# Expert stage of a graph-attention and mixture-of-experts kernel: 71 blocks of 128 rows instead of 39 blocks of 256

### Which function is being tuned?

```python
x = x + gnn(layernorm(x), adj)                    # x: 4096 x 256; masked attention, adj 4096 x 4096
xf = layernorm(x)
gate_logits = xf @ gate_w.T                       # 8 experts
weights, indices = top_k(gate_logits, 2); weights = softmax(weights)
combine = zeros(N, E) with weights added at indices
for e in range(8):                                # D = 256, H = 768
    h = silu(xf @ w1[e].T) * (xf @ w3[e].T)
    y = h @ w2[e].T
    out = out + combine[:, e:e + 1] * y
x = x + out
```

### What does the change do?

The block becomes 128 rows, so the stage has 71 blocks. A unit of ScalarE's and VectorE's work stays 256 wide, but is now two chunks of the middle layer of one block: 3 units a block. `first` moves 128 columns for each weight load, in 24 matmuls a unit; `second` still moves 256 columns, 6 matmuls a unit. There are three `ps_y` accumulators in place of two that were used together. The next block's transposes are issued in unit 1 of 3 (before: in chunk 3 of 6), the copies to `xs_t` stand behind unit 2 of 3 (before: chunk 4 of 6). `second` still lags by two units. Row buffers, padding writes and the zero fill of `ys_d` follow the new block size.

```diff
-TB = 256
+TB = 128
...
+    HU = 2
+    UNITS = HC // HU
+    UW = HU * TB
+    assert UNITS == BU and TBT == 1
     PASSES = NB // BU
+    REST = NB - BU * PASSES
     S2_LAG = 2
-    AHEAD = 3
+    AHEAD = 1
...
-        ps_ab = [pb(f"ps_ab{i}", [P, 2, TB]) for i in range(BU)]
-        ps_y = [pb(f"ps_y{i}", [P, 512]) for i in range(TBT)]
+        ps_ab = [pb(f"ps_ab{i}", [P, 2, UW]) for i in range(BU)]
+        ps_y = [pb(f"ps_y{i}", [P, 512]) for i in range(BU)]
...
+            def first(n, b, u, e):
+
+                if not is_first(b):
+                    pe.wait_ge(s_hid, b * UNITS + u - BU + 1)
+                for j in range(HU):
+                    for i in range(2):
+                        terms = [(c, a, w) for c in range(DC) for w, a in TERMS]
+                        for m, (c, a, w) in enumerate(terms):
+                            at = c * H + (u * HU + j) * P
+                            last = pe.matmul(ps_ab[u][:, i, j * TB:(j + 1) * TB],
+                                             w_all[w][:, bass.ds(e, 1), i, at:at + P].rearrange("p e n -> p (e n)"),
+                                             xs_t[a][:, n % BU, c, :], start=(m == 0), stop=(m == len(terms) - 1))
                 last.then_inc(s_ab, 1)
...
+            def second(n, b, u, e):
+
+                if u == 0 and not (isinstance(b, int) and b < BU):
+                    pe.wait_ge(s_y, b - BU + 1)
+                if u == 0:
                     pe.wait_ge(s_ready_2, e + 1)
-                pe.wait_ge(s_hhi, k + 1)
-                pe.wait_ge(s_hlo, k + 1)
-                for q in range(TBT):
+                pe.wait_ge(s_hhi, b * UNITS + u + 1)
+                pe.wait_ge(s_hlo, b * UNITS + u + 1)
+                for j in range(HU):
+                    hc = u * HU + j
                     for a, w in TERMS:
-                        last = pe.matmul(ps_y[q][:, 0:D], h_w[a][:, hc % BU, q * P:(q + 1) * P],
+                        last = pe.matmul(ps_y[n % BU][:, 0:D], h_w[a][:, u, j * TB:(j + 1) * TB],
...
+                for u in range(UNITS):
+                    first(n, b, u, e)
+                    if u == AHEAD and not is_last(b):
                         held[n + 1] = expert(b + 1)
-                    if hc >= S2_LAG:
-                        second(b, hc - S2_LAG, e)
+                    if u >= S2_LAG:
+                        second(n, b, u - S2_LAG, e)
                     elif not is_first(b):
-                        second(b - 1, HC - S2_LAG + hc, e_before)
-                    if hc == AHEAD and not is_last(b):
+                        second(n - 1, b - 1, UNITS - S2_LAG + u, e_before)
+                    if u == AHEAD and not is_last(b):
                         pe.wait_ge(s_xr[(n + 1) % BU], (it + (n + 1) // BU) * 16 + 16)
                         transposes(n + 1, b + 1)
...
+                for u in range(UNITS):
+                    if u == S2_LAG and not is_first(b):
+                        y_out(n - 1, b - 1)
+                    silu(b, u)
+                    if u >= 1:
+                        high(b, u - 1)
                     elif not is_first(b):
-                        high(b - 1, HC - 1)
-                    if hc == AHEAD + 1 and not is_last(b):
+                        high(b - 1, UNITS - 1)
+                    if u == AHEAD + 1 and not is_last(b):
                         x_high(b + 1, n + 1)
...
+                for u in range(UNITS):
+                    hidden(b, u)
+                    if u >= 1:
+                        low(b, u - 1)
                     elif not is_first(b):
-                        low(b - 1, HC - 1)
-                    if hc == AHEAD + 1 and not is_last(b):
+                        low(b - 1, UNITS - 1)
+                    if u == AHEAD + 1 and not is_last(b):
                         x_low(b + 1, n + 1)
```

More of the change, by code:

```diff
@@ L114, in attention @@
     ROUND = 1.5 * 2.0 ** 23
-    FILLS = 6
+    FILL = 12
     ctx = ExitStack()
@@ L361, in _ @@
             sp.wait_ge(s_const, FILLED)
[L362 to L365, removed]
+            fill = ys_d.rearrange("(a p) d -> p a d", p=P)
+            for i in range(0, NB, FILL):
+                n = min(FILL, NB - i)
+                sp.dma_start(fill[:, i:i + n, :], zero[:, :].bitcast(fp32)[:, None, :]
+                             .to_broadcast([P, n, D])).then_inc(s_fill, 16)
             def one_pass(it):
@@ L405, in _ @@
             sp.wait_ge(s_pad, 16 * E)
-            sp.wait_ge(s_fill, 16 * FILLS)
+            sp.wait_ge(s_fill, 16 * (-(-NB // FILL)))
         @block.gpsimd
@@ L1091, in experts @@
     BU = 3
-    assert NB % BU == 0 and HC % BU == 0
+    HU = 2
+    UNITS = HC // HU
+    UW = HU * TB
+    assert UNITS == BU and TBT == 1
     PASSES = NB // BU
+    REST = NB - BU * PASSES
     S2_LAG = 2
-    AHEAD = 3
+    AHEAD = 1
     PIECES = 3 * E
@@ L1117, in sem @@
             return ctx.enter_context(nc.semaphore(name))
-        ps_ab = [pb(f"ps_ab{i}", [P, 2, TB]) for i in range(BU)]
-        ps_y = [pb(f"ps_y{i}", [P, 512]) for i in range(TBT)]
+        ps_ab = [pb(f"ps_ab{i}", [P, 2, UW]) for i in range(BU)]
+        ps_y = [pb(f"ps_y{i}", [P, 512]) for i in range(BU)]
         ps_t = [pb(f"ps_t{i}", [P, 512]) for i in range(2)]
         w_all = [sb(f"w_{h}", [P, E, 3, DC * H], fp16) for h in ("hi", "lo")]
-        x_rows = sb("x_rows", [P, BU, TBT, ROW], fp16)
+        x_rows = sb("x_rows", [P, BU, ROW], fp16)
         xs_t = [sb(f"xs_t_{h}", [P, BU, DC, TB], fp16) for h in ("hi", "lo")]
[L1127 to L1130, removed]
+        act_a = sb("act_a", [P, BU, UW], fp32)
+        hid = sb("hid", [P, BU, UW], fp32)
+        h_w = [sb(f"h_{h}", [P, BU, UW], fp16) for h in ("hi", "lo")]
+        y_sb = sb("y_sb", [P, D], fp32)
         stage, ident16, y_at, mix, eid, row0, limits = (
@@ L1189, in passes @@
                 step(n, 0)
-            with eng.Fori(1, PASSES - 1) as it:
+            with eng.Fori(1, PASSES) as it:
                 for n in range(BU):
                     step(n, it)
-            for n in range(BU):
-                step(n, PASSES - 1)
+            for n in range(REST):
+                step(n, PASSES)
         def is_first(b):
@@ L1212, in step @@
                 at = sp.value_load(row0[0:1, bass.ds(b, 1)], min_val=0, max_val=E * REGION - TB)
-                src = xs_d[bass.ds(at, TB), :].rearrange("(q p) r -> p q r", p=P)
+                src = xs_d[bass.ds(at, TB), :]
                 sp.compute_val(src.offset * 2)
@@ L1216, in step @@
                     sp.wait_ge(s_tps, b - BU + 1)
-                sp.dma_start(x_rows[:, n, :, :], src).then_inc(s_xr[n], 16)
+                sp.dma_start(x_rows[:, n, :], src).then_inc(s_xr[n], 16)
             passes(sp, step)
@@ L1308, in transposes @@
                     for c in range(DC):
-                        for q in range(TBT):
-                            at = c * TB + q * P
-                            last = pe.transpose(dst[:, at:at + P],
-                                                x_rows[:, n % BU, q, h * D + c * P:h * D + (c + 1) * P], ident16[:, :])
+                        last = pe.transpose(dst[:, c * TB:(c + 1) * TB],
+                                            x_rows[:, n % BU, h * D + c * P:h * D + (c + 1) * P], ident16[:, :])
@@ L1313, in transposes @@
                 last.then_inc(s_tps, 1)
[L1315 to L1325, removed]
-                last.then_inc(s_ab, 1)
@@ L1328, in second @@
[L1328 to L1333, removed]
+            def first(n, b, u, e):
[9 more added lines that the diff above has]
+                                             xs_t[a][:, n % BU, c, :], start=(m == 0), stop=(m == len(terms) - 1))
+                last.then_inc(s_ab, 1)
@@ L1342, in second @@
                                          stop=(hc == HC - 1 and (a, w) == TERMS[-1]))
-                last.then_inc(s_y_ps if hc == HC - 1 else s_h_used, 1)
+                last.then_inc(s_y_ps if u == UNITS - 1 else s_h_used, 1)
             def expert(b):
@@ L1361, in step @@
                 pe.wait_ge(s_txlo, b + 1)
-                for hc in range(HC):
-                    first(n, b, hc, e)
-                    if hc == AHEAD and not is_last(b):
+                for u in range(UNITS):
+                    first(n, b, u, e)
+                    if u == AHEAD and not is_last(b):
                         held[n + 1] = expert(b + 1)
-                    if hc >= S2_LAG:
-                        second(b, hc - S2_LAG, e)
+                    if u >= S2_LAG:
+                        second(n, b, u - S2_LAG, e)
                     elif not is_first(b):
-                        second(b - 1, HC - S2_LAG + hc, e_before)
-                    if hc == AHEAD and not is_last(b):
+                        second(n - 1, b - 1, UNITS - S2_LAG + u, e_before)
+                    if u == AHEAD and not is_last(b):
                         pe.wait_ge(s_xr[(n + 1) % BU], (it + (n + 1) // BU) * 16 + 16)
@@ L1377, in _ @@
```

(64 more changed lines are left out.)

### Where does the old version spend its time?

How to read it: one execution, slowest core, us unless ns; L and a number is a source line. 1 busy time by engine, 2 the same in 40 slices (tenths; PEclk the granted TensorE clock), 3 DMA queues, 4 the chain that set the end, 5 groups by cost and what they waited for, 6 DMA issues and landing times. The chain is left out here.

```text
span 1412.3 us, 33365 instructions
## 1 busy us (share of the span) xinstructions
PE 1263.7 (89%) x11620; PEld 1097.2 (78%) x11621; DVE 1028.7 (73%) x1785; ACT 698.6 (49%) x1090; POOL 406.9 (29%) x316
## 2 busy tenths in 40 slices
PE   2899999999999989999999827888899999999990
PEld 1788888878878878788888715766688888888880
DVE  5789999999989979989999847777633333333444
ACT  2746656655656556556665612333244444444432
POOL 3400020122012202220223338999700000002787
PEclk7999999999999999999999968999999999999996
DMA  9510011030021210300201234444211111112735
GB/s 321 186 38 24 16 54 46 23 91 31 9 84 31 66 34 24 91 27 13 83 31 31 91 101 161 142 124 145 75 43 37 45 45 45 37 45 85 227 90 179
DMA packets 99616, 108.40 MB, mean 77 GB/s; under 512 B 6144, under 2 KB 91392, under 8 KB 99520
## 3 DMA queue, kind: packets, MB, share of 16 engines
q1 hardware_dynamic: 77776, 60.84, 14.1%
q0 software_dynamic: 10048, 34.87, 7.8%
q10 hardware_dynamic: 11696, 11.27, 2.4%
HBM read 67.64 MB, written 39.32 MB: 76 GB/s over the span
## 5 line engine op out<-in xcount | busy, mean ns | idle before, releaser
L573 PE MATMUL ps_scores<-qT_hi,kT_hi 128*128 128x256 f16 x1024 | 281.6, 275 | 13.4 <-issue 13.4
L1470 DVE SCALAR_TENSOR_TENSOR hid<-act_a,ps_ab 128x256 f32<-128x256 f32 x234 | 98.4, 421 | 260.0 <-ACT act_a L1405 256.8
L600 PE MATMUL ps_out<-val_hi,p_hi 128*128 128x257 f16 x1024 | 282.1, 276 | 5.6 <-DVE x_io L869 4.1
L573 PE MATMUL ps_scores<-qT_hi,kT_lo 128*128 128x256 f16 x1024 | 282.0, 275 | 0.0
L573 PE MATMUL ps_scores<-qT_lo,kT_hi 128*128 128x256 f16 x1024 | 281.7, 275 | 0.0
L600 PE MATMUL ps_out<-val_hi,p_lo 128*128 128x257 f16 x1024 | 279.8, 273 | 0.0
L600 PE MATMUL ps_out<-val_lo,p_hi 128*128 128x256 f16 x1024 | 278.4, 272 | 0.0
L1323 PE MATMUL ps_ab<-xs_t_hi,w_hi 128*128 128x256 f16 x936 | 257.4, 275 | 3.2 <-DVE xs_t_lo L1461 2.6
L1323 PE MATMUL ps_ab<-xs_t_lo,w_hi 128*128 128x256 f16 x936 | 257.3, 275 | 0.0
L1323 PE MATMUL ps_ab<-xs_t_hi,w_lo 128*128 128x256 f16 x936 | 257.3, 275 | 0.0
L1405 ACT ACTIVATE act_a<-ps_ab 128x256 f32<-128x256 f32 x234 | 89.6, 383 | 313.5 <-PE ps_ab L1323 313.5
(11 more groups left out here) (202 smaller groups left out, 2292.2 us busy)
## 6 DMA issues: line engine op xcount, KB each, us to landing
stage<-in_adj SPq DMA_DIRECT2D x64, 256.0 KB, 5.8
stage<-in_w_t POOLq DMA_DIRECT2D x21, 768.0 KB, 5.0
ys_d<-zero SPq DMA_DIRECT2D x6, 1664.0 KB, 14.2
x_rows<-xs_d SPq DMA_DIRECT2D x39, 256.0 KB, 2.7
ys_d<-y_sb ACTq DMA_DIRECT2D x39, 256.0 KB, 2.1
t_sb<-in_x SPq DMA_DIRECT2D x8, 512.0 KB, 8.2
x_io<-in_x SPq DMA_DIRECT2D x16, 256.0 KB, 2.8
x_d<-x_io SPq DMA_DIRECT2D x16, 256.0 KB, 2.1
```

The source lines that it names most:

```text
L573: last = pe.matmul(ps_s[n % 2][:, s, :], kT[a][:, c, kt * P:(kt + 1) * P], q_t[w][:, r, c, :], start=(i == 0), stop=(i == len(terms) - 1))
L600: last = pe.matmul(ps_o[q][:, 0:width], (p_hi, p_lo)[a][:, slot, s * QB + q * P:s * QB + (q + 1) * P], val[w][:, kt, 0:width], start=(g == ...
L1470: dve.scalar_tensor_tensor(hid[:, hc % BU, :], act_a[:, hc % BU, :], H_SCALE, ps_ab[hc % BU][:, 1, :], ALU.mult, ALU.mult).then_inc(s_hid, 1)
```

### How fast was the old version?

| | us |
|---|---|
| median of 3 runs | 1405.38 |
| lowest, highest | 1403.93, 1407.71 |
| span of the profiled execution | 1412.3 |
| PE busy in the span | 1263.7 (89%) |
| DVE busy | 1028.7 (73%) |
| ACT busy | 698.6 (49%) |
| POOL busy | 406.9 (29%) |

### Faster or slower?

The edit cost 15.5% of the run time.

| | before | after |
|---|---|---|
| median, us | 1405.29 (4 runs) | 1621.99 (4 runs) |
| lowest to highest, us | 1403.93 to 1407.71 | 1620.29 to 1626.12 |
| ratio after to before | | 1.1545, 95% interval 1.1527 to 1.1564 |
| span of the profiled execution, us | 1412.3 | 1619.3 |
| PE busy, us | 1263.7 | 1352.5 |

The change costs 217 us; 33 us had been forecast. First the page after: the summary, the slices of PE and of the granted clock, and the two groups of `first` and `second` with their idle time.

The account below looks back on a forecast made before the run. TensorE was taken to set the pace: 1000 + 44 x 7.2 = 1317 us for the store, against 1293, is 24 us later; with 6 to 12 us for dynamic addresses, +33 us. Predicted 1438 us, 8 times in 10 between 1408 and 1472.

Parts of the forecast that it names:

- 33 us had been forecast: Whole kernel: store 24 us later plus 6 to 12 us for dynamic weight addresses, taken as +33 us.
- TensorE sets the pace, and the blocks set the end: Expert stage: TensorE's last chain runs through matmuls to the y store at 1293 us, then about 119 us.
- 119 us behind the 60th y store: Kernel's end: gathers and sums after the y store take about 119 us, which the change leaves alone.
- The 60th store: Last gathers wait for an estimated 60 new blocks: 1000 + 44 x 7.2 = 1317 us, against 1293 before.
- A 128-column matmul costs 56 ns: TensorE's `first`: 72 matmuls a block counted at 56 ns, the time of a 128-column transpose with weight load.
- 2 to 4 ns: `first`: possible extra per 128-column matmul over the transposes for dynamic weight addresses, giving 6 to 12 us.
- Each block stalls 0.9 to 1.0 us for the late copies: Block boundary: xs_t copies end some 1.65 us after `first`, with 0.76 us of `second` between; blocks take 7.2 us.
- 71 blocks of 6.2 us without stalls: TensorE in the expert stage: 71 blocks, 441 us, against 39 old ones, 485 us; saves over 40 us.
- The forecast of 1438 us: Whole kernel's time after the change; 8 times in 10 between 1408 and 1472 us, slower by over 0.3% 0.85.
- `h_lo` at 1.52 us delays blocks to 8.3 us while GpSimd splits weights: Until about 1000 us, h_lo takes 1.52 us instead of 0.42, ahead of the xs_t copy: blocks 8.3 us or more.
- 16 or 17 blocks had been forecast: Expert stage: some 16 or 17 blocks done by 1000 us, at 8.3 us or more each.

### Why was the prediction wrong: a matmul's price without its address?

The main cause of the 217 us is the address arithmetic in TensorE's instruction stream. A block of 128 rows has as many register operations for the weight addresses of `first` as one of 256 rows, 48, because the expert is known only at run time. With 71 blocks in place of 39 the stream has 1.8 times as many of them, and each stands beside half the time of matmuls. For one unit of `first`, before, 8 register operations stand beside 12 matmuls of 256 columns, 1.31 us; after, 16 beside 24 matmuls of 128 columns, which would take 1.34 us and took 1.61 to 1.93. With the weight addresses fixed and nothing else changed the kernel took 1432.6 us, 189 less than the 1622.0 with them, and the block fell from 10.15 to 7.37 us. Less than half of these 2.78 us, 1.33, lay inside `first`; 1.71 us were holes between `first` and `second`, and the wait at the boundary grew by 0.30 us. ("Unit" is a stretch of 256 columns of work for ScalarE and VectorE; all times in the table run from start to start.)

| kernel | register operations in a unit of `first` | its matmuls at 56 ns (wide ones at 109 ns) | its 24 narrow (12 wide) matmuls take |
|---|---|---|---|
| before, 256 columns | 8 | 1.31 us | 1.31 us |
| before, cut to 2 x 128 columns | 8 | 1.34 us | 1.34 us |
| after | 16 | 1.34 us | 1.61 to 1.93 us |
| after, w_lo fixed | 8 | 1.34 us | 1.34 to 1.35 us |
| after, all fixed | 0 | 1.34 us | 1.34 to 1.35 us |

Point by point:

- "TensorE sets the pace, and the blocks set the end" was right. But the end was forecast at 119 us behind the 60th y store; at 10.15 us a block the 68th came late enough (1557.5 us) to hold the last gathers, and the end came 62 us behind it. The 60th store, forecast for 1317 us, was at 1475.0 us (at 1306.4 us with fixed addresses); 1475 + 119 would be 1594, so this second wait is 25 us of the span.
- "A 128-column matmul costs 56 ns" was the step that failed. The 56 ns were read from transposes, whose addresses are fixed. For the matmuls of `first`, with a weight load before each, the number holds where the addresses are fixed: 24 took 1.34 us. With runtime addresses three of them took 236 ns in place of 168 in the group shown, 237 at the median. The prediction allowed "2 to 4 ns" a matmul for this, 6 to 12 us in all, which no row of the trace before shows; it was worth 189 us.
- The allowance also left out the read of the expert's number. PE was idle for 0.86 us a block at it in the new kernel (33.7 us in 39 waits), where the read started 0.12 us after the last `first` matmul before it. Once the addresses were fixed it started 0.83 us before that matmul, and taking it out changed nothing (1431.9 against 1432.6 us). Why a group takes 236 ns the recorded durations do not say: its two register operations take 32 + 46 = 78 ns, less than the 168 ns of its matmuls.
- "Each block stalls 0.9 to 1.0 us for the late copies" was right in mechanism and size: 1.0 us of idle time a block with fixed addresses, 0.7 with runtime ones. With the copies a unit earlier, fixed addresses and no read of the number the kernel fell from 1431.9 to 1375.3 us, and the block from 7.37 to 6.21. With runtime addresses the same move of the copies gave 44 us, and 24 matmuls of `first` still took 1.68 to 1.91 us.
- "71 blocks of 6.2 us without stalls" was right once GpSimd had split the weights: 6.21 us measured with fixed addresses, no read and early copies, and the time of that kernel, 1375.3 us, is under that of the kernel before, ratio 0.9781. The saved padding is real, about 30 us. The forecast of 1438 us is nearly the 1432.6 us of the new kernel with fixed addresses. That is partly luck: its blocks took 7.37 us and not 7.2, but the early ones less than forecast.
- "`h_lo` at 1.52 us delays blocks to 8.3 us while GpSimd splits weights" named a real loss and made it too large. With fixed addresses, no read and early copies TensorE waited for `h_lo` there (14.8 us in 32 waits between 880 and 1000 us), and most blocks took 7.4 to 7.5 us in place of 6.21. With fixed addresses and late copies most took 7.4 to 7.5 us as well, so the two losses did not add up, and 19 y stores lay before 1000 us where 16 or 17 blocks had been forecast. In the changed kernel it was 13: its blocks took mostly 10 to 11 us there, as later.

One reading of the new trace would have misled. Its page names ACT's `h_hi` for 54.9 us of idle time before `second`, and DVE's copy for 62.6 us before the next block's first matmul. Only the copy is at fault. In the block looked at, the `h_hi` that `second` needs had ended 2.85 us before it started; the one named is the next, which ended 0.12 us before, and in that time the trace records the read of the expert's number and what follows it, from 1208.58 to 1209.57 us. And neither name points at the slow matmuls of `first`, which show no idle time at all.

What stays open: whether the hole in each group is the two register operations' own time or the weight load's wait for the result (95 ns behind the start of the operation in the records). Fewer operations and none were tried; the same number placed earlier was not. Open too is why the kernel with only w_lo fixed lost 37 us more than the one with all addresses fixed before its 32nd y store, although `first` itself ran at 1.34 us a unit later on.

### What carries over to other kernels?

Count the register operations between TensorE's matmuls, not only the matmuls: 8 beside 24 matmuls of 128 columns did not slow them here (1.34 us for the 24, as with none); with 16 they took 1.61 to 1.93 us, a block was 2.78 us longer than with none, the holes behind `first` included, and the kernel 189 us. Read the price of a matmul from one with the same kind of address: the transposes, with fixed addresses, gave 56 ns here, and `first` with runtime addresses took 67 to 81. When blocks are made smaller, let one runtime address serve several matmuls in a row, as it did for two halves of 128 columns here (1411 us, one run, against 1405 to 1410), and put the copies for the next block a unit earlier, which took the block from 7.37 to 6.21 us here with fixed addresses.

### What did the runs show of the hardware that was not expected?

- The first register operation cost nothing and the second did. Three 128-column matmuls and their weight loads took 168 ns with no register operation between them and the same with one (1.34 to 1.35 us for 24 matmuls); with two the group took 237 ns at the median.
- A read of one number into a TensorE register, 0.30 us itself and 0.89 to 0.96 us up to the start of the next matmul, cost nothing measurable where it started 0.83 us before the matmul ahead of it (1431.9 us without it, one run, against 1432.6), and left 0.86 us of idle time a block where it started 0.12 us after that matmul.
- Cutting 256-column matmuls into two of 128 columns, weights loaded again each time, left the block at 12.57 against 12.43 us, and a unit of `first` at 1.34 against 1.31 us.
